# Projection piece ahead of the values in each head's TensorE program

## Chip, cores and metric

The kernel runs on one core of a Trainium2 chip. The metric is the device time of one execution in microseconds; the median of three runs of the kernel before is 606.36 us (606.12 to 608.35).

## What is computed

Images are cut into 64 patches of 28x28 pixels and projected to 128 numbers each; with a class token (65 rows) and 512 text rows they make a sequence of 577 rows for each of four batches. One attention block (8 heads) and one block of eight experts with a gelu follow, each behind a normalisation. Everything is f32. The part around the change is the attention:

```python
q = (x @ Wq).reshape(b, s, H, K)
k = (x @ Wk).reshape(b, s, H, K)
v = (x @ Wv).reshape(b, s, H, D)
scores = jnp.einsum('bqhk,bshk->hbqs', q, k) / np.sqrt(K).astype(np.float32)
scores = jnp.where(scores == 0, jnp.float32(-1000000000.0), scores)
att = jax.nn.softmax(scores, axis=-1)
o = jnp.einsum('hbqs,bshd->bqhd', att, v).reshape(b, s, H * D)
o = o @ Wo + bo
y = o + x
```

The kernel folds `Wo` into `Wv` beforehand (`VO`), so that the product with the values gives a head's share of the output at once.

## The kernel before

The rows are handled in 20 tiles of 128 queries: four batches, each with five tiles (t = 0 to 3 full, t = 4 with 65 rows). Each tile goes through 8 heads, so the attention is one loop of 160 iterations, unrolled, and each engine has its program for it written out by hand, with semaphores between them. Below, "iteration 0 to 7" is the iteration's place in its tile (the head number), and four letters stand for the pieces of TensorE's program.

- **S**, `scores(i + 3)` (L1134): four matmuls, the scores of the head three ahead, into one of two PSUM slots. It waits until VectorE has taken the head two before it out of that slot (`max_done`).
- **T**, `turn(i)` (L1145): five transposes of the probabilities of head i into the PSUM area `PT`, of which there is one. It waits for the exponentials of head i and for ScalarE's copy of the turned head i - 1 (`pt_evac`). Ahead of the transposes stand small matmuls for the routing of the tile before: a transpose of `x3` in iteration 2 (L1167), two matmuls for the logits in iteration 3 (L1173), two for the ranks in iteration 7 (L1179, L1180).
- **V**, `values(i - 1)` (L1159): the product of the turned probabilities of head i - 1 with the values, into PSUM `O`. It waits for `pt_evac` of that head and until VectorE has added head i - 2 to the output rows (`y_done`), because `O` is single too.
- **F**, `fill(*FILL_AT[i])`: a projection piece into PSUM `Q`. `FILL_AT` says which iterations have one: iteration 0 the queries of the next tile (L1104); in the first three batches, for the batch after, iterations 2 and 4 of the tiles t = 0 to 3 a chunk of the keys (L1099) and their iterations 6 and 7 a half of the values (L1113); in the tile t = 4 the halves are in iterations 2 and 3. So a tile has a piece in iterations 0, 2, 4, 6, 7 (t = 0 to 3) or 0, 2, 3 (t = 4), and in the last batch in iteration 0 alone, but for the last tile, which has none. F waits until `Q` is free of the piece before it.

ScalarE's program in iteration i: exponentials of head i + 1 (L449, waits for VectorE's masking of it), copy of the turned head i out of `PT` (L457), then its share of F(i): the queries' or the keys' high half (L427, L419) or the whole half of the values (L441).

VectorE's program in iteration i: in even iterations a reciprocal (L820); `add_head(i - 2)` (L830), which waits for V of head i - 2, the one that TensorE runs in its iteration i - 1; `zero_marks(i + 2)` (L805); a step or two of the routing; `mask_and_max(i + 2)` (L812), which ends with a small read of the accumulator and frees the score slot; then the low half of the piece F(i - 1), for queries (L767) and keys (L787). VectorE has no share in the halves of the values.

SyncE copies the queries crosswise within SBUF once both low halves are there (L351, L352), for the first scores of the next tile. GpSimd does small routing steps.

Of the kernel before, what the change touches and what calls it, by code (L numbers as in the profile page):

```python
# [16 lines left out]
def early_fusion_kernel(  # L17
# [44 lines left out]
    FILL_AT = {}  # L62
# [34 lines left out]
    with ExitStack() as ctx:  # L97
# [599 lines left out]
        def _(dve):  # L697
# [74 lines left out]
            def key_low(b, h):  # L772
                _, region, _ = FILL["keys", b, h // 2]
                half = slice(h % 2 * K, h % 2 * K + K)
                dve.wait_ge(kh_done, h + 1)
                last = nc.vector.tensor_tensor(KHL[b % 2][K:2 * K, h, :], regions[region][half, AT:AT + SP],
                                               KHL[b % 2][0:K, h, :].bitcast(F32), ALU.subtract)
                if h % 2 == 1:
                    last.then_inc(free[region], 1)

            def key_chunk_low(b, pair, c):
                _, region, _ = FILL["chunk", b, pair, c]
                a, z = CHUNKS[c]
                for h in (2 * pair, 2 * pair + 1):
                    half = slice(h % 2 * K, h % 2 * K + K)
                    dve.wait_ge(kh_done, H + (b - 1) * 2 * H + 4 * pair + 2 * c + h % 2 + 1)
                    last = nc.vector.tensor_tensor(KHL[b % 2][K:2 * K, h, a:z], regions[region][half, 0:z - a],  # L787
                                                   KHL[b % 2][0:K, h, a:z].bitcast(F32), ALU.subtract)
                last.then_inc(free[region], 1)
# [237 lines left out]
        def _(pe):  # L1027
# [52 lines left out]
            def released(fill):  # L1080
                if fill[0] == "queries":
                    pe.wait_ge(q_lo, 2 * (fill[1] + 1))
                else:
                    pe.wait_ge(free[FILL[fill][1]], GIVEN[fill])

            def fill(kind, *of):
                _, region, before = FILL[kind, *of]
                to = regions[region]
                if before:
                    released(before)  # L1090
                if kind == "keys":
                    b, pair = of
                    for a, z in CHUNKS:
                        last = nc.tensor.matmul(to[:, AT + a:AT + z], WkS[:, pair * P:(pair + 1) * P], xT_all[:, b, a:z],
                                                start=True, stop=True)
                if kind == "chunk":
                    b, pair, c = of
                    a, z = CHUNKS[c]
                    last = nc.tensor.matmul(to[:, 0:z - a], WkS[:, pair * P:(pair + 1) * P], xT_all[:, b, a:z],  # L1099
                                            start=True, stop=True)  # L1100
                if kind == "queries":
                    b, t = divmod(of[0], NT)
                    for i in range(H // 2):
                        last = nc.tensor.matmul(to[:, i * P:(i + 1) * P], WqS[:, i * P:(i + 1) * P],  # L1104
                                                xT_all[:, b, t * P:(t + 1) * P], start=True, stop=True)
                if kind == "values":
                    b, t = of
                    for c in range(2):
                        last = nc.tensor.matmul(to[:, c * 512:(c + 1) * 512], xT_all[:, b, t * P:(t + 1) * P],
                                                VO[:, c * 512:(c + 1) * 512], start=True, stop=True)  # L1110
                if kind == "half":
                    b, t, c = of
                    last = nc.tensor.matmul(to[:, :], xT_all[:, b, t * P:(t + 1) * P], VO[:, c * 512:(c + 1) * 512],  # L1113
                                            start=True, stop=True)
                last.then_inc(filled, 1)

            def scores(g):
                r, h = divmod(g, H)
                b = r // NT
                if g >= 2:  # L1120
                    pe.wait_ge(max_done, g - 1)
                else:
                    released(LAST_BEFORE[g])
                if h == 0:
                    pe.wait_ge(q_crossed, 32 * (r + 1))
                if h == 0 and r % NT == 0:
                    if b:
                        released(("chunk", b, NX - 1, 1))
                    else:
                        released(("keys", 0, H // 2 - 2))  # L1130
                        released(("keys", 0, H // 2 - 1))
                for a, z in CHUNKS:
                    for part, query in enumerate((QS, QX)):
                        last = nc.tensor.matmul(slots[g % 2][:, AT + a:AT + z], query[:, r % 2, h, :],  # L1134
                                                KHL[b % 2][:, h, a:z], start=(part == 0), stop=(part == 1))
                last.then_inc(scored, 1)

            def turn(g):
                pe.wait_ge(exp_done, g + 1)
                if g >= 1:  # L1140
                    pe.wait_ge(pt_evac, g)
                route(g)
                for t in range(NT):
                    n = P if t < NX else TAIL
                    last = nc.tensor.transpose(PTf[0:n, t * P:(t + 1) * P], prob[:, g % 2, t * P:t * P + n], ident[:, :])  # L1145
                last.then_inc(p_turned, 1)

            def values(g):
                r, h = divmod(g, H)
                b = r // NT  # L1150
                pe.wait_ge(pt_evac, g + 1)
                if g >= 1:
                    pe.wait_ge(y_done, g)
                if h == 0 and r % NT == 0:
                    for region, n in enumerate(VALUES_FREE[b]):
                        pe.wait_ge(free[region], n)
                for t in range(NT):
                    n = P if t < NX else TAIL
                    last = nc.tensor.matmul(O[:, 0:D], pT[0:n, g % 2, t * P:(t + 1) * P],  # L1159
                                            Vt[b % 2][0:n, t, h * D:(h + 1) * D], start=(t == 0), stop=(t == NX))  # L1160
                last.then_inc(pv_done, 1)
# [21 lines left out]
            def route(i):  # L1183
                if due(i, TURN):
                    turn_tile(tile(i, TURN))
                if due(i, ROUTE):
                    route_tile(tile(i, ROUTE))
                if due(i, RANK):
                    rank_tile(tile(i, RANK))
# [8 lines left out]
            for i in range(LAST):  # L1198
                if i + 3 < LAST:
                    scores(i + 3)  # L1200
                turn(i)
                if i >= 1:
                    values(i - 1)
                if i in FILL_AT:
                    fill(*FILL_AT[i])
            values(LAST - 1)
            released(LAST_IN[PREP])
            pe.wait_ge(ld_experts, 16 * 4)
# [81 lines left out]
```

## Time and profile before

| what | value |
|---|---|
| median of 3 runs | 606.36 us |
| the profiled execution's own time | 607.82 us |
| its span, first to last instruction | 605.9 us |
| TensorE busy (matmuls) | 546.0 us, 90% |
| TensorE weight loads | 501.9 us, 83% |
| VectorE busy | 435.1 us, 72% |
| ScalarE busy | 363.3 us, 60% |
| GpSimd busy | 171.3 us, 28% |
| first and last V matmul start | 85.9 us, 509.5 us |

The profiled execution is 1.5 us above the median, and 1.9 us of its time lies outside the span. The loop takes some 424 us of it. In rows of the timeline, a matmul's end is modelled and reaches some tenths of a microsecond over the start of the next matmul, so the pace of TensorE is read from start to start. An engine's idle time stands in square brackets behind a row.

### The profile page before, as it was taken

The page shows a single profiled execution, that of the slowest core. Times are in us where ns is not written, and L with a number is a line of the kernel's source. Part 1 is how long each engine was busy: PE and PEld are TensorE (multiplying, and loading weights), DVE is VectorE, ACT ScalarE, POOL GpSimd, SP SyncE. Part 2 cuts the span into 40 slices and gives each one's busy share as a digit, 9 for nine tenths or more (in the row PEclk, how much of TensorE's full clock was granted, in tenths as well). Part 3 has the DMA queues.
Part 4 walks back from the last instruction along what each step waited for, and adds up shares of the span by engine and source line. Part 5 has one row for each costly group of instructions (what it writes and reads, how often), then busy time and mean ns, then how long its engine had stood idle before and what let it go on. Part 6 is the DMA issues. An engine that isn't in the chain of part 4 may idle for free. (4 is left out here: it accounts for less than half of the span.)

```text
span 605.9 us, 13177 instructions
## 1 busy us (share of the span) xinstructions
PE 546.0 (90%) x4058; PEld 501.9 (83%) x4059; DVE 435.1 (72%) x1258; ACT 363.3 (60%) x852; POOL 171.3 (28%) x396
## 2 busy tenths in 40 slices
PE   3897699999999999999999999999999996188983
PEld 3895469999989998998999999999999995077882
DVE  2412677988978988888798897878888885356662
ACT  3103457766767767777676776677767763145551
POOL 3101000023133223223223323313332334524333
PEclk9556899999999999999999999999999998579998
DMA  9809499510110110110011011011101100031000
GB/s 265 186 2 308 104 276 273 136 36 6 37 40 6 36 41 5 35 40 20 22 40 41 2 39 40 3 40 41 27 15 38 41 6 7 16 98 35 20 25 6
DMA packets 38298, 37.18 MB, mean 61 GB/s; under 512 B 2965, under 2 KB 32383, under 8 KB 38108
## 3 DMA queue, kind: packets, MB, share of 16 engines
q1 hardware_dynamic: 33820, 32.07, 21.4%
q0 software_dynamic: 1728, 3.02, 1.7%
q10 hardware_dynamic: 2688, 1.32, 0.9%
q8 instruction: 32, 0.52, 0.3%
q14 instruction: 30, 0.25, 0.1%
HBM read 12.90 MB, written 13.60 MB: 44 GB/s over the span
## 5 line engine op out<-in xcount | busy, mean ns | idle before, releaser
L1159 PE MATMUL O<-V,stage 128*128 128x128 f32 (+1 forms) x1600 | 205.9, 276 | 0.8 <-DVE y_row L830 0.8
L1159 PEld LDWEIGHTS O<-V,stage 128*128 128x128 f32 (+1 forms) x1600 | 191.1, 192 | 2.2 <-issue 1.8
L457 ACT ACTIVATE stage<-PT 128x640 f32<-128x640 f32 x160 | 112.1, 700 | 22.6 <-PE PT L1145 21.8
L449 ACT ACTIVATE prob<-stage,rmax 128x577 f32<-128x577 f32 x160 | 123.6, 772 | 3.3 <-DVE rmax L812 2.3
L805 DVE TENSOR_SCALAR stage<-SL 128x577 f32<-128x577 f32 x160 | 119.7, 748 | 4.7 <-PE SL L1134 4.4
L812 DVE CUSTOM_DVE_ANT_0 stage<-SL,stage 128x577 f32<-128x577 f32 x160 | 120.6, 753 | 1.1
L1134 PE MATMUL SL<-KHL,QS 128*128 128x290 f32 x320 | 117.1, 380 | 4.4 <-issue 4.3
L1145 PE MATMUL PT<-ident,prob 128*128 128x128 f32 (+1 forms) x800 | 115.3, 275 | 0.9
L830 DVE SCALAR_TENSOR_TENSOR y_row<-O,rden,y_row 128x128 f32<-128x128 f32 x160 | 56.1, 351 | 63.5 <-PE O L1159 57.7
L1145 PEld LDWEIGHTS PT<-ident,prob 128*128 128x128 f32 (+1 forms) x800 | 93.0, 142 | 3.3 <-issue 3.3
L1134 PE MATMUL SL<-KHL,QX 128*128 128x290 f32 x320 | 90.9, 298 | 0.0
L1134 PEld LDWEIGHTS SL<-KHL,QS 128*128 128x128 f32 x320 | 61.0, 191 | 15.9 <-issue 9.7
L609 POOL TENSOR_TENSOR spread<-stat,eps 128x1 f32<-128x1 f32 x40 | 7.6, 190 | 221.1 <-DVE stat L846 221.1
L1134 PEld LDWEIGHTS SL<-KHL,QX 128*128 128x128 f32 x320 | 61.2, 191 | 8.2 <-issue 7.4
L441 ACT ACTIVATE V<-Q 128x512 f32<-128x512 f32 x33 | 19.7, 598 | 48.9 <-PE Q L1113 48.9
L532 ACT ACTIVATE V<-SL,xT_all 128x128 f32<-128x128 f32 x100 | 28.5, 368 | 22.3 <-PE SL L1231 22.3
L427 ACT ACTIVATE QS<-Q 64x512 fp32r<-64x512 f32 x40 | 23.7, 593 | 22.3 <-PE Q L1104 21.8
L688 POOL DMA_INDIRECT out_dram<-y_row,idx x25 | 24.9, 995 | 42.0 <-DVE y_row L984 41.2
L1231 PE MATMUL SL<-y_row,xT_all 128*128 128x128 f32 x200 | 30.6, 300 | 5.7 <-DVE xT_all L994 3.9
L1113 PE MATMUL Q<-VO,xT_all 128*128 128x512 f32 x66 | 34.7, 607 | 0.0
L1231 PEld LDWEIGHTS SL<-y_row,xT_all 128*128 128x128 f32 x200 | 26.3, 205 | 9.6 <-DVE xT_all L994 8.4
L419 ACT ACTIVATE KHL<-Q 64x290 fp32r<-64x290 f32 (+1 forms) x48 | 19.5, 407 | 21.0 <-PE Q L1099 20.4
(162 smaller groups left out, 701.1 us busy)
## 6 DMA issues: line engine op xcount, KB each, us to landing
QX<-QS SPq DMA_DIRECT2D x40, 256.0 KB, 3.7
rows_by_expert<-blank SPq DMA_DIRECT2D x8, 1254.0 KB, 13.6
stage<-in_x_dram SPq DMA_DIRECT2D x12, 196.0 KB
stage<-in_L_ffn_W_dram SPq DMA_DIRECT2D x1, 2048.0 KB, 8.6
stage<-in_L_tok_W_dram SPq DMA_DIRECT2D x1, 1176.0 KB, 5.3
V<-rows_by_expert SPq DMA_DIRECT2D x17, 66.0 KB, 1.9
h_row<-in_txt_dram ACTq DMA_DIRECT2D x4, 256.0 KB, 12.7
V<-in_L_attn_Wv_dram SPq DMA_DIRECT2D x1, 512.0 KB, 6.7
```

Source lines behind the costliest of these rows:

```text
L449: nc.scalar.activation(prob[:, g % 2, :], score[:, g % 2, :], ACT.Exp, bias=rmax[:, g % 2:g % 2 + 1], scale=-1.0, accum_out=den[:, g % 4:g ...
L457: nc.scalar.activation(pT[:, g % 2, :], PTf[:, 0:NT * P], ACT.Copy).then_inc(pt_evac, 1)
L532: last = nc.scalar.activation(hidT[:, s, c * P:(c + 1) * P], SL[:, s, c * P:(c + 1) * P], ACT.Gelu, bias=w1[:, s, FF + c:FF + c + 1])
L688: nc.gpsimd.indirect_dma_start(out=out_rows, out_offset=bass.IndirectOffsetOnAxis(ap=idx[:, s:s + 1], axis=0), in_=yo[:, s, :], in_offset= ...
L805: nc.vector.tensor_scalar(zero_mark[:, :], slots[g % 2][:, AT:AT + S], 0.0, -1e9 * K ** 0.5, ALU.is_equal, ALU.mult).then_inc(z_done, 1)
L812: nc.vector.tensor_tensor_reduce(score[:, g % 2, :], slots[g % 2][:, AT:AT + S], zero_mark[:, :], -(K ** -0.5), 3e38, ALU.add, ALU.min, rm ...
L830: nc.vector.scalar_tensor_tensor(out=y_row[:, r, :], in0=O[:, 0:D], scalar=rden[:, g % 4:g % 4 + 1], in1=y_row[:, r, :], op0=ALU.mult, op1 ...
L1113: last = nc.tensor.matmul(to[:, :], xT_all[:, b, t * P:(t + 1) * P], VO[:, c * 512:(c + 1) * 512], start=True, stop=True)
L1134: last = nc.tensor.matmul(slots[g % 2][:, AT + a:AT + z], query[:, r % 2, h, :], KHL[b % 2][:, h, a:z], start=(part == 0), stop=(part == 1))
L1145: last = nc.tensor.transpose(PTf[0:n, t * P:(t + 1) * P], prob[:, g % 2, t * P:t * P + n], ident[:, :])
L1159: last = nc.tensor.matmul(O[:, 0:D], pT[0:n, g % 2, t * P:(t + 1) * P], Vt[b % 2][0:n, t, h * D:(h + 1) * D], start=(t == 0), stop=(t == NX))
L1231: last = nc.tensor.matmul(SL[:, s, c * P:(c + 1) * P], w1[:, s, c * P:(c + 1) * P], fT[:, s, :], start=True, stop=True)
```

## The change

In the body of TensorE's loop the call of `fill` moves from behind `values` to ahead of it. No other engine's program changes, and no instruction is added or taken away.

```diff
@@ -1199,10 +1199,10 @@
                 if i + 3 < LAST:
                     scores(i + 3)
                 turn(i)
+                if i in FILL_AT:
+                    fill(*FILL_AT[i])
                 if i >= 1:
                     values(i - 1)
-                if i in FILL_AT:
-                    fill(*FILL_AT[i])
             values(LAST - 1)
```

## Rows read from the trace of the kernel before

**Rows 1.** The page's head: engines' busy time, and the granted clock in 40 slices.

```profile
PE 546.0 (90%) x4058; PEld 501.9 (83%) x4059; DVE 435.1 (72%) x1258; ACT 363.3 (60%) x852; POOL 171.3 (28%) x396
PEclk9556899999999999999999999999999998579998
```

**Rows 2.** One tile's stretch: length, busy of PE, PEld, DVE, ACT, POOL, granted clock, DMA.

```profile
200.00:222.20 22.20, 22.04 (x175) 20.44 (x174) 18.76 (x55) 16.07 (x38) 6.72 (x17) 1.00 0.11 28
```

**Rows 3.** Waits of the whole span: who for whom, us in total, times, longest.

```profile
DVE y_row L830 <- PE O L1159: 57.7, 79, 1.4
...
PEld PT L1167 <- issue: 5.1, 17, 0.3
...
PEld PT L1145 <- issue: 3.3, 12, 0.3
```

**Rows 4.** Timeline, iterations 4 to 6 of a tile with all pieces: start, length, engine, line.

```profile
202.89 1.28 PE L1159 MATMUL O<-V,stage 128*128 128x128 f32 x10
...
204.01 0.65 PE L1099 MATMUL Q<-xT_all,WkS 128*128 128x288 f32 x2
...
204.70 0.84 ACT L419 ACTIVATE KHL<-Q 64x288 fp32r<-64x288 f32 x2 [0.90 <-PE Q L1099]
...
205.58 1.28 PE L1159 MATMUL O<-V,stage 128*128 128x128 f32 x10
...
206.17 0.08 DVE L812 DVE_READ_ACCUMULATOR2_ANT rmax<- 128x1 f32 x1
...
206.60 0.71 ACT L457 ACTIVATE stage<-PT 128x640 f32<-128x640 f32 x1
...
207.10 0.29 PE L1134 MATMUL SL<-KHL,QX 128*128 128x288 f32 x1
...
207.42 0.53 PEld L1145 LDWEIGHTS PT<-ident,prob 128*128 128x128 f32 x5 [0.27 <-issue]
...
209.18 1.02 PE L1113 MATMUL Q<-VO,xT_all 128*128 128x512 f32 x2
...
209.29 0.08 DVE L812 DVE_READ_ACCUMULATOR2_ANT rmax<- 128x1 f32 x1
```

**Rows 5.** Timeline, iterations 0 to 2 of the tile behind it.

```profile
214.38 1.28 PE L1159 MATMUL O<-V,stage 128*128 128x128 f32 x10
...
215.49 1.06 PE L1104 MATMUL Q<-xT_all,WqS 128*128 128x128 f32 x8
215.69 0.35 DVE L830 SCALAR_TENSOR_TENSOR y_row<-O,rden,y_row 128x128 f32<-128x128 f32 x1 [1.25 <-PE O L1159]
...
217.54 1.41 DVE L767 TENSOR_TENSOR QS<-Q,QS 64x512 fp32r<-64x512 f32 x2
...
218.58 0.70 ACT L457 ACTIVATE stage<-PT 128x640 f32<-128x640 f32 x1
...
219.24 0.35 DVE L830 SCALAR_TENSOR_TENSOR y_row<-O,rden,y_row 128x128 f32<-128x128 f32 x1
219.38 0.30 PE L1167 MATMUL PT<-ident,x 128*128 128x128 f32 x1
...
219.52 0.71 PE L1145 MATMUL PT<-ident,prob 128*128 128x128 f32 x5
...
220.07 1.28 PE L1159 MATMUL O<-V,stage 128*128 128x128 f32 x10
...
221.04 0.08 DVE L812 DVE_READ_ACCUMULATOR2_ANT rmax<- 128x1 f32 x1
```

**Rows 6.** Timeline in the last batch, iterations 2 and 3: a score slot freed late.

```profile
418.20 1.28 PE L1159 MATMUL O<-V,stage 128*128 128x128 f32 x10
...
419.17 0.08 DVE L812 DVE_READ_ACCUMULATOR2_ANT rmax<- 128x1 f32 x1
...
419.30 0.40 PE L1134 MATMUL SL<-KHL,QS 128*128 128x290 f32 x1
419.54 0.30 PE L1134 MATMUL SL<-KHL,QX 128*128 128x290 f32 x1
```

## The prediction, made before the changed kernel was run

> **What bounds the kernel now.** The page comes first. TensorE is busy 90% of the span, VectorE 72%, ScalarE 60%; the granted clock stands at 9 (full) in every slice of the loop [rows 1]. In one tile of it TensorE is busy 22.04 of 22.20 us, VectorE 18.76, ScalarE 16.07 [rows 2]. So TensorE's stream bounds the loop and the change takes nothing from it: it can pay or cost only through the gaps, and a TensorE without gaps would run the same matmuls in the same time. The list of waits says which gaps there are. TensorE's weight loads stand idle 17 times for 5.1 us ahead of L1167 (iteration 2) and 12 times for 3.3 us ahead of T (iteration 6); VectorE waits for V 79 times, 57.7 us [rows 3]. The timeline then says what the gaps wait for, and how much room there is on VectorE.
>
> In iteration 4 the key chunk F stands behind V (204.01). ScalarE has copied the turned head and idles 0.90 us for it, starts its part at 204.70, does the next exponentials, and so its next copy out of `PT` runs 206.60 to 207.31. T wants to start right behind the start of the last score matmul (207.10), but its weights are loaded at 207.42, behind a gap of 0.27 [rows 4]. The same happens behind F(0): ScalarE's copy ends at 219.28 and L1167 starts at 219.38 [rows 5]. These are ScalarE's delays, and their cause is that the piece comes late.
>
> **Lengths that the sum uses.** Two V in a row start 2.69 apart with a chunk between them (202.89, 205.58); the chunk is 0.65 long with 0.16 of overlap, so 0.49 of stream, which leaves 2.20 for S, T and V. V is 1.11 of stream and then F(0) starts (214.38, 215.49). F(0) is 1.06 - 0.16 = 0.90, a half of the values 1.02 - 0.16 = 0.86 [rows 4, 5]. The transpose L1167 adds 0.14 (219.38 to 219.52) [rows 5].
>
> **Part 1, what goes.** With F ahead of V, F's matmuls are done 1.11 us earlier, next to the copy out of `PT` on ScalarE. In iteration 4 ScalarE can start on the chunk at 204.70 - 0.90 = 203.80 (F(4)'s matmuls then end at 202.89 + 0.65 = 203.54) [rows 4], in iteration 0 on the queries right behind its copy too, about 1.1 earlier. Both are more than the 0.27 by which its copy is late. The gap behind F(0) is what the way from V to V over two iterations has too much: 220.07 - 214.38 = 5.69, less 2 x 2.20, 0.90 and 0.14, so 0.25 [rows 5], in 18 tiles (the first tile's F(0) has no V ahead of it and stays where it was); the one behind F(4) is 0.27 in 12 tiles. Gain: 18 x 0.25 + 12 x 0.27 = 7.7 us.
>
> **Part 2, what comes: VectorE's chain behind V(7).** V now ends later by the length of its F, and VectorE's iteration begins with `add_head`, which waits for V. In iteration 0 the V that slips is that of head 7, by 0.90. Behind it VectorE has an unbroken chain: add at 215.69, two heads' maskings with the low half of the queries (217.54, 1.41 long) between them, and the second masking's read ends at 221.12. V(7)'s shown end is 214.38 + 1.28 = 215.66, its stream's end 0.16 before that. So the chain is 0.16 + (221.12 - 215.66) = 5.62 us long [rows 5]. The next S needs its end. How fast S starts then is seen where it waited before: read over at 419.25, first score matmul shown at 419.30, the second at 419.54. S and T share 2.20 - 1.11 = 1.09 us among nine matmuls, so one of S's is some 0.13 of stream, and the first really began at 419.41 or so: 0.16 to 0.17 behind the read; I take 0.17. That fits V before it (418.20 + 1.11 = 419.31, 0.1 of delay) [rows 6]. Chain and restart: 5.79 us.
>
> What TensorE has in the same time, from the end of V(7)'s stream to that S: now F(0) 0.90, an iteration 2.20, S, L1167, T, V 2.34 and F(2), in all 5.44 + F(2). So before it covered the chain where there is an F(2) (5.93), and nearly where there is none (0.1 of wait). After the change F(0) lies ahead of V(7), and F(2) ahead of the last V, still inside: 4.54 + F(2). The wait is 5.79 less that:
> - F(2) a key chunk, 11 tiles (t = 0 to 3 of the first three batches without the very first): 5.79 - 5.03 = 0.76, together 8.4.
> - F(2) a half of values, 3 tiles: 5.79 - 5.40 = 0.39, together 1.2.
> - no F(2), 4 tiles of the last batch: 5.79 - 4.54 = 1.25, less the 0.1 that is waited now, together 4.6.
>
> Cost: 14.2 us. The wait may show in two places: V of iteration 2 also waits for an add (219.59 now [rows 5], 0.9 later relative to V), and that part lies inside the same sum, as S is later still. F(2) has to wait for the low queries too, 0.1 or so, also inside. Other work behind the moved F: SyncE's crossing of the queries is 0.8 later than now against TensorE, but has until iteration 5, three iterations; GpSimd's steps hang on VectorE's routing steps and have iterations of room.
>
> **Part 3, V(3) behind F(4).** It slips by 0.49. From its shown end (202.89 + 1.28 = 204.17) to the read's end at 206.25 are 2.08 us, now hidden by the chunk behind V. Afterwards: 0.16 + 2.08 + 0.17 = 2.41 against an iteration of 2.20, so 0.21 of wait. The next read ends 3.12 later (209.37, with the low keys in between), against 2.20 + 0.86 = 3.06: 0.06 more [rows 4]. Then VectorE, with no low half to do, waits for V again. 12 tiles x 0.27 = 3.2 us. Where VectorE is still late from part 2 it just reaches V(3), by the length of its iterations 3 and 4, so I add nothing for it; if it doesn't, up to 0.5 per tile comes on top, 6 us.
>
> **Part 4, F(6), F(7) and F(3).** V slips by 0.86 there, but VectorE has no low half to do behind these, and waits over a microsecond for V now [rows 5]: nothing, and if that cover were gone, it would be counted in part 2 already.
>
> **Sum.** -7.7 + 14.2 + 3.2 = +9.7 us, and the profiled execution's 607.8 becomes 617.5. The median lies 1.5 under it: **616.0 us**, 1.6% slower.
>
> Bounds: without the 0.17 of restart at 18 + 24 waits, 7 us less, 608.9. With part 3's addition 622.0.
>
> The Trainium skill ("Perfetto Trace Analysis", Identifying the Most-Contended Engine) says to find the engine with the highest occupancy and to close its gaps. Read so, the 8 us of gaps on TensorE are the whole matter and the sum is part 1 alone. The row speaks against it: VectorE is at 85% in the tile [rows 2] and yet owns the longest chain over two and a half iterations, because the low halves come in lumps.
>
> **Rivals.** (a) *Only ScalarE's delays count*: VectorE takes the later V within its waits. For it: 57.7 us of waits for V [rows 3], 1.25 just ahead of the chain [rows 5]. Against: that wait lies ahead of the chain and not within it, so it can't shorten it. It decides when the chain behind V(7) is at most 5.03, or 4.54 in the last batch. Then part 1 alone holds: 606.4 - 7.7 = 598.7 us. This is the other side, faster.
>
> (b) *Gain and loss cancel*: the chain costs only what part 1 gives, as would be with restarts of nothing and a shorter masking: 606 to 609 us.
>
> (c) *VectorE stays late into iteration 5*, so that parts 2 and 3 add up: 616.0 + 6 = 622 us.
>
> (d) *The clock falls in the new waits.* The granted clock is 1.00 in the tile with gaps of 0.25 and 0.27 [rows 2]; the new ones are up to 1.25. An iteration at 1.2 in place of 2.4 GHz costs 2.2 us more; once per tile in 18 tiles gives 40 us, 655 us. The Trainium skill ("TensorE: Matmul & The Clock Gate", A second HAM failure mode: psum-queue depth-cycling) tells of a kernel whose frequent short pauses between groups of matmuls made the clock go to and fro. By that the trace of before should show it already, with 30 such pauses; it doesn't.
>
> **Chances.** My forecast 0.70; (a) 0.12; (b) 0.10; (c) 0.07; (d) 0.01. The range goes from 606.0, which takes in (b), to 620.5, short of (c): it leaves out (a), (c) and (d), 2 in 10. The forecast's own range is 609 to 620.5. About 0.5% is what a measurement of this kernel can tell from no change. Faster by more than that is (a), 0.12; within it (b), 0.10; slower the rest, 0.78.
>
> **What would show it.** Part 1: no idle weight loads ahead of L1167 and of T in iteration 6, ScalarE's waits for F shorter. Part 2: VectorE's wait list for V smaller in total, and a new wait of S on `rmax` (or of V on `y_row`) in iterations 2 and 3, about 0.8 in most tiles and 1.25 in the last batch. Part 3: iterations 6 and 7 with waits of S of 0.2 and 0.06. The clock stays full. It would be wrong if VectorE's chain behind V(7) ran shorter than 5.46 us from V's shown end, or if S waits nowhere for VectorE longer than now.

## The result, and the profile after

| | before | after |
|---|---|---|
| median us, runs taken on the same chip | 607.18 (606.12 to 608.35) | 616.84 (616.35 to 617.64) |
| ratio after to before | | 1.0157 (95% interval 1.0136 to 1.0178) |
| the profiled execution's own time / span | 607.82 / 605.9 | 617.64 / 615.7 |
| first to last V matmul | 85.9 to 509.5, 423.6 long | 86.0 to 519.2, 433.2 long |

The change makes the kernel 1.6% slower. The forecast was 616.0 us, its range 606.0 to 620.5. All of the 9.6 us lie in the loop, as the last line of the table shows.

The page of the kernel after, head and clock (to be held against [rows 1]):

```profile
PE 553.5 (90%) x4058; PEld 504.8 (82%) x4059; DVE 435.7 (71%) x1258; ACT 370.5 (60%) x852; POOL 171.2 (28%) x396
...
PEclk9556899999999999999999999999999999569998
```

A tile's stretch, columns as in [rows 2]:

```profile
200.00:222.69 22.69, 22.60 (x174) 20.69 (x174) 18.84 (x55) 16.49 (x38) 6.71 (x17) 1.00 0.11 27
```

A tile now takes 22.69 us where it took 22.2, VectorE's work in it is the same, and the clock is still full. TensorE shows as busy as before though it waits more. The shown ends of matmuls reach over the start of the next one, which fills short gaps, and a group that stands at a wait is shown longer (below, V with 1.35 in place of 1.28 and the chunk with 0.76 in place of 0.65). So the share of busy time hides the waits.

The waits of the kernel after, to be held against [rows 3]:

```profile
DVE y_row L830 <- PE O L1159: 67.4, 96, 1.6
...
PEld O L1159 <- issue: 22.2, 73, 0.9
ACT prob L449 <- DVE rmax L812: 18.6, 42, 1.5
...
PEld SL L1134 <- DVE rmax L812: 4.8, 18, 0.3
...
ACT QS L427 <- PE Q L1104: 3.6, 19, 0.2
...
PE O L1159 <- DVE y_row L830: 2.9, 5, 0.7
```

The idle weight loads ahead of L1167 (5.1 us) and of T (3.3 us) are gone from the list, and ScalarE waits 3.6 us in 19 times for the queries where it waited 21.8 us in 19 times. VectorE's waits for V have grown, from 57.7 to 67.4 us. In their place ScalarE waits for VectorE's masking (18.6 us), and V's weights stand idle 73 times. These 22.2 us are more than twice what the loop got longer, so most of them are no loss: where F stands ahead of V, the weights of V can stand idle while F's matmuls still run. What is lost has to be read from the starts of V, in the timeline of iterations 0 to 2 of a tile and the first score matmul behind them (columns as in [rows 4]; to be held against [rows 5]):

```profile
217.34 1.28 PE L1159 MATMUL O<-V,stage 128*128 128x128 f32 x10
...
218.66 0.35 DVE L830 SCALAR_TENSOR_TENSOR y_row<-O,rden,y_row 128x128 f32<-128x128 f32 x1 [1.27 <-PE O L1159]
...
220.51 1.41 DVE L767 TENSOR_TENSOR QS<-Q,QS 64x512 fp32r<-64x512 f32 x2
...
221.97 0.30 PEld L1099 LDWEIGHTS Q<-xT_all,WkS 128*128 128x128 f32 x2 [0.19 <-DVE QS L767]
221.97 0.76 PE L1099 MATMUL Q<-xT_all,WkS 128*128 128x290 f32 x2
...
222.21 0.35 DVE L830 SCALAR_TENSOR_TENSOR y_row<-O,rden,y_row 128x128 f32<-128x128 f32 x1
...
222.70 1.35 PE L1159 MATMUL O<-V,stage 128*128 128x128 f32 x10
...
224.01 0.08 DVE L812 DVE_READ_ACCUMULATOR2_ANT rmax<- 128x1 f32 x1
...
224.14 0.19 PEld L1134 LDWEIGHTS SL<-KHL,QS 128*128 128x128 f32 x1 [0.28 <-DVE rmax L812]
224.14 0.40 PE L1134 MATMUL SL<-KHL,QS 128*128 128x290 f32 x1
```

V(7) is shown to end at 217.34 + 1.28 = 218.62, and the read that frees the score slot ends at 224.09: 5.47 us, where it was 5.46. VectorE's chain has the same length; the work that TensorE has beside it is 0.90 shorter. On the way it waits three times: F(2) for the low queries (221.92), V(1) for the add that ends at 222.56, S for the read at 224.09. V starts 222.70 - 217.34 = 5.36 later, with 0.07 more before its stream begins (1.35 against 1.28), so 5.43; less two iterations (4.40), 0.14 and 0.49, the wait so far is 0.40. V's stream then ends at 222.77 + 1.11 = 223.88 and S's begins at 224.25 by the same reckoning as in [rows 6]: 0.37 more. In all 0.77, forecast 0.76.

The same place in the last batch, where no F(2) helps to cover the chain:

```profile
440.01 1.28 PE L1159 MATMUL O<-V,stage 128*128 128x128 f32 x10
...
445.37 1.35 PE L1159 MATMUL O<-V,stage 128*128 128x128 f32 x10 [0.70 <-DVE y_row L830]
...
446.67 0.08 DVE L812 DVE_READ_ACCUMULATOR2_ANT rmax<- 128x1 f32 x1
...
446.81 0.40 PE L1134 MATMUL SL<-KHL,QS 128*128 128x290 f32 x1
```

V(1) comes 5.36 + 0.07 behind V(7), less 4.40 and 0.14, so it waits 0.89; S waits 0.36 more. In all 1.25, as forecast.

Iterations 4 to 7 of the tile above: the first and the last V, VectorE's add of head 3, and each read that frees a slot with the first score matmul behind it:

```profile
228.19 1.27 PE L1159 MATMUL O<-V,stage 128*128 128x128 f32 x10
...
229.12 0.08 DVE L812 DVE_READ_ACCUMULATOR2_ANT rmax<- 128x1 f32 x1
...
229.25 0.40 PE L1134 MATMUL SL<-KHL,QS 128*128 128x290 f32 x1
...
229.50 0.35 DVE L830 SCALAR_TENSOR_TENSOR y_row<-O,rden,y_row 128x128 f32<-128x128 f32 x1 [0.30 <-PE O L1159]
...
231.46 0.08 DVE L812 DVE_READ_ACCUMULATOR2_ANT rmax<- 128x1 f32 x1
...
231.59 0.40 PE L1134 MATMUL SL<-KHL,QS 128*128 128x290 f32 x1
...
234.58 0.08 DVE L812 DVE_READ_ACCUMULATOR2_ANT rmax<- 128x1 f32 x1
...
234.72 0.40 PE L1134 MATMUL SL<-KHL,QS 128*128 128x290 f32 x1
...
236.97 1.28 PE L1159 MATMUL O<-V,stage 128*128 128x128 f32 x10
```

Each of these S begins 0.05 or 0.06 behind the end of a read: TensorE goes at VectorE's pace. From V(3) to V(6) it takes 8.78 us, of which three iterations are 6.60, F(6) and F(7) 1.72, and the rank matmuls 0.2; 0.26 is waited, forecast 0.27 (0.21 and 0.06). The places differ a little: 0.06, 0.12 and 0.07 in iterations 5, 6 and 7.

The whole loop can be checked in the same way, by kinds of tile. The lengths, in us, run from the start of one V(7) to the next:

| tiles | before | after | longer by | forecast |
|---|---|---|---|---|
| all pieces (11) | 22.24 | 22.70 | 0.46 | 0.51 = 0.76 + 0.27 - 0.25 - 0.27 |
| t = 4 of the first three batches (3) | 21.17 | 21.34 | 0.17 | 0.14 = 0.39 - 0.25 |
| last batch, t = 0 to 2 (3) | 19.60 | 20.50 | 0.90 | 0.90 = 1.25 - 0.1 - 0.25 |

The tile t = 3 of the last batch is 0.92 longer too, if the 0.90 of F(0) is added that falls out of it with the move. Two of the eleven differ: they are longer by 0.65 and 0.70.

### The profile page after: what moved, and what is told of

Same layout as the page of the kernel before. It is cut to its first block and busy times, and to the rows that moved or that the text cites. A ratio compares the mean times of both kernels' runs of the same rounds, so it can differ in the third digit from the quotient of the medians.

```text
span 615.7 us, 13177 instructions
## 1 busy us (share of the span) xinstructions
PE 553.5 (90%) x4058; PEld 504.8 (82%) x4059; DVE 435.7 (71%) x1258; ACT 370.5 (60%) x852; POOL 171.2 (28%) x396
## 5 line engine op out<-in xcount | busy, mean ns | idle before, releaser
L1159 PEld LDWEIGHTS O<-V,stage 128*128 128x128 f32 (+1 forms) x1600 | 194.4, 191 | 26.1 <-issue 22.2
L449 ACT ACTIVATE prob<-stage,rmax 128x577 f32<-128x577 f32 x160 | 124.4, 778 | 21.5 <-DVE rmax L812 18.6
L1134 PE MATMUL SL<-KHL,QS 128*128 128x290 f32 x320 | 105.7, 344 | 5.7 <-issue 4.3
L830 DVE SCALAR_TENSOR_TENSOR y_row<-O,rden,y_row 128x128 f32<-128x128 f32 x160 | 56.1, 351 | 72.7 <-PE O L1159 67.4
L1054 PE MATMUL Q<-stage 84*128 84x128 f32 x112 | 26.8, 418 | 5.4 <-DMA stage<-in_x_dram 5.4
L1054 PEld LDWEIGHTS Q<-stage 84*128 84x128 f32 x112 | 26.5, 313 | 5.6 <-issue 5.6
L449 ACT ACTIVATION_READ_ACCUMULATOR prob<-stage,rmax 128x1 f32 x160 | 30.3, 189 | 0.0
```

Of the source, the lines that this page charges most:

```text
L449: nc.scalar.activation(prob[:, g % 2, :], score[:, g % 2, :], ACT.Exp, bias=rmax[:, g % 2:g % 2 + 1], scale=-1.0, accum_out=den[:, g % 4:g ...
L830: nc.vector.scalar_tensor_tensor(out=y_row[:, r, :], in0=O[:, 0:D], scalar=rden[:, g % 4:g % 4 + 1], in1=y_row[:, r, :], op0=ALU.mult, op1 ...
L1054: last = nc.tensor.matmul(Q[:, 0:B * NPATCH].rearrange("p (g w) -> p g w", w=GRID)[:, rows, :], WtT[:, j, :], Xv[:, rows, :, j], start=(j ...
```

## Experiments

The runs are named e1 to e10 in the order in which they were made. Each ratio is to runs of the kernel before on the same chip. The kernel before took 608.3 us beside e1 to e4, 609.4 beside e5 to e8 and 608.3 beside e9 and e10, so times are compared by their ratio to it. "Loop" is the time from the start of the first V to the start of the last in the profiled execution, 423.6 before and 433.2 after. What lies outside the loop took 183 to 186 us in these executions, so ratio and loop can disagree by some 2 us; where a sum is checked, the loop is used.

### e1: only the queries' piece ahead of V

```diff
+                early = i in FILL_AT and FILL_AT[i][0] == "queries"
+                if early:
+                    fill(*FILL_AT[i])
                 if i >= 1:
                     values(i - 1)
-                if i in FILL_AT:
+                if i in FILL_AT and not early:
                     fill(*FILL_AT[i])
```

> Edit: only the queries' piece F(0) stands ahead of V; chunks and halves stay behind V as in the kernel before. Theory 1 (VectorE's chain behind V(7)): nearly the whole loss is here. Gain behind F(0) 18 x 0.25 = 4.5, cost of the chain 14.2, the gap at iteration 6 stays as it was: 607.2 - 4.5 + 14.2 = 616.9 us, as slow as the changed kernel (616.84). Theory 2 (the loss comes from every piece, by its length; queries are 18 x 0.90 = 16 of some 53 us of moved pieces): a third of 9.7, about 610.4 us.

Measured: 621.6 us, ratio 1.0218 (1.0193 to 1.0243), loop 436.8. Theory 2 falls: the queries' piece alone carries the whole loss. It even costs 13.3 us where the whole change costs 9.6, and that theory 1 had not said. The timeline of iteration 2 says why:

```profile
224.03 0.35 DVE L830 SCALAR_TENSOR_TENSOR y_row<-O,rden,y_row 128x128 f32<-128x128 f32 x1
...
224.53 1.35 PE L1159 MATMUL O<-V,stage 128*128 128x128 f32 x10 [0.68 <-DVE y_row L830]
...
225.72 0.65 PE L1099 MATMUL Q<-xT_all,WkS 128*128 128x290 f32 x2
225.83 0.08 DVE L812 DVE_READ_ACCUMULATOR2_ANT rmax<- 128x1 f32 x1
```

V(1) waits for the add of the head before it, which stands in the same chain behind the low queries. V waits first, and the chunk F(2) comes behind it: V starts at 224.53 + 0.07, and from there V and F(2) are 1.60 long, up to 226.2, when the read (225.91) has long ended. So the add sets the pace, not the read. Counted from V(7)'s stream (219.17) to here, V starts 5.43 later (0.07 included), 0.89 more than 4.40 + 0.14. In the changed kernel F(2) stands ahead of V and lies in that wait. So a tile loses 0.89 here in place of 0.77 with a chunk in iteration 2, and in place of 0.39 with a half: 11 x 0.12 + 3 x 0.5 = 2.8 us, most of the 3.6 that the loops differ by. Of the rest, 0.4 is in the first tile.

### e2: everything but the queries ahead of V

```diff
+                early = i in FILL_AT and FILL_AT[i][0] != "queries"
```

(the rest as above)

> Edit: chunks and halves ahead of V, the queries' piece behind it as before. Theory 1: the 0.27 at iteration 6 goes in 12 tiles (3.2) and comes back as waits of S of 0.21 and 0.06 in iterations 6 and 7 (3.2): 607.2 us, the same as before. Theory 2 (by length): two thirds of 9.7, about 613.6 us.

Measured: 609.4 us, ratio 1.0022 (1.0007 to 1.0037), loop 425.8. Gain and loss nearly cancel, as theory 1 has it, and theory 2 (613.6 us, 1.011) falls. But the loop is 2.2 longer, and the loss sits elsewhere than expected:

```profile
220.74 1.28 PE L1159 MATMUL O<-V,stage 128*128 128x128 f32 x10
...
225.80 1.27 PE L1159 MATMUL O<-V,stage 128*128 128x128 f32 x10
...
227.07 0.08 DVE L812 DVE_READ_ACCUMULATOR2_ANT rmax<- 128x1 f32 x1
...
227.21 0.40 PE L1134 MATMUL SL<-KHL,QS 128*128 128x290 f32 x1
...
PE SL L1134 <- DMA QX<-QS: 0.9, 1, 0.9
```

V(3)'s stream ends at 225.80 + 1.11 = 226.91, and S's begins at 227.31: 0.40 of wait in iteration 5. The chain goes from V(1) (shown end 222.02) over the low keys of F(2) to the read at 227.15, 5.13 us, and with 0.16 and 0.17 it is 5.46 against TensorE's 2.20 + 0.17 + 2.20 + 0.49 = 5.06. So there is a third chain of the same kind, behind V(1), which F(2) behind V(1) had covered. It had no term in the prediction; in the changed kernel most of it lies in the 0.77 that TensorE is set back already, and 0.06 is left in iteration 5. With 0.40 lost and the gap of 0.27 gained, a tile with all pieces is 0.12 longer than before, 1.3 us in eleven tiles. Another 0.8 is lost in the first tile, where the first scores of the next tile wait 0.9 for SyncE's crossing of the queries (last row, from the list of waits).

### e3 and e4: the chain made shorter, with the change and without

```diff
+                m = P if r < 2 else 8
                 nc.vector.tensor_tensor(
-                    QS[K:2 * K, r % 2, par::2, :],
+                    QS[K:2 * K, r % 2, par::2, 0:m],
```

(both operands are cut in the same way)

> Edit: changed kernel, but VectorE's low half of the queries covers 8 of 128 columns from the third tile's queries on, so its two operations of 0.69 shrink to some 0.13 each; the chain behind V(7) is 1.1 shorter, 4.7 in place of 5.79. The rest of the low half isn't computed. Theory 1: the waits in iterations 2 and 3 go, but for 0.1 in four tiles; what remains is the gain of 7.7 and part 3's cost of 3.2: 607.2 - 7.7 + 3.2 + 0.5 = 603.2 us, faster than before. Theory 3 (the later V costs through the O and y_row handshake or through PSUM traffic of the piece, not through VectorE's load): stays at about 616.

> Edit: kernel before with the same shortened low half (8 of 128 columns; the rest isn't computed). Theory 1: the chain was covered by F(0) behind V(7), so almost nothing: only the 0.1 of wait in four tiles goes, 606.8 us. Theory 3: also 607. A theory in which VectorE's load bounds the kernel before: 1.1 x 18 = 20 us less, 587 us.

Measured: with the change 606.22 us, ratio 0.9966 (0.9953 to 0.9979), loop 421.3; without it 607.55 us, ratio 0.9992 (0.9978 to 1.0006), loop 422.7. The rest of the low half is left out. Two rows of the run with the change:

```profile
217.66 0.41 DVE L768 TENSOR_TENSOR QS<-Q,QS 64x32 fp32r<-64x32 f32 x2
...
PE SL L1135 <- DMA QX<-QS: 0.8, 1, 0.8
```

With 1.0 us less in VectorE's chain (the pair of low operations is shown 0.41 long, not 1.41), the change is worth 1.4 us of loop in the other direction; with the full chain it costs 9.6. And the same microsecond taken from the kernel before gives 0.9 in the loop, of 18 that VectorE no longer works. That shows the cause: the loss is this chain against this cover. It is not VectorE's load, which costs nothing in the kernel before, nor the handshake over `O`, nor the piece's writing beside ScalarE's reading, which are the same with the short chain. The run with the change was expected to give 603.2 us; it fell 2 us short. About 0.8 of that is in the first tile, where the scores of the next tile again wait for the crossing of the queries (second row). Most of the rest is the chain behind V(1) in the tiles with all pieces: 0.41 is waited in iteration 5, where 0.27 was expected for part 3.

### e7: the chain made longer, without the change

```diff
+        twice = sb("twice", [P, H // 2, P], F32R)
...
+                if par == 0:
+                    nc.vector.tensor_tensor(
+                        twice[K:2 * K, :, :],
+                        regions[region][K * par:K * par + K, 0:H // 2 * P].rearrange("p (i m) -> p i m", m=P),
+                        QS[0:K, r % 2, par::2, :].bitcast(F32), ALU.subtract)
                 nc.vector.tensor_tensor(
                     QS[K:2 * K, r % 2, par::2, :],
```

> Edit: kernel before, with one more operation of 0.7 us on VectorE in each queries' low half (written to a buffer that nobody reads). Theory 1 with the wait that the first batch of runs showed (V in iteration 2 waits for an add whose chain from the end of V(7) is 4.30 long): 4.30 + 0.72 = 5.02 against 4.31 of TensorE and a gap of 0.25 that is there already: 0.46 more in 18 tiles, 8.3, and 0.3 for S in four tiles, 1.1: 9.4 us more than the kernel before, ratio 1.0155, as much as the change itself. Theory of a free VectorE (it is busy 72%): no change.

Measured: 616.93 us, ratio 1.0126 (1.0103 to 1.0148), loop 431.3. So one operation of 0.69 us more per tile, on an engine that is 72% busy, costs 7.7 us in a kernel bound by TensorE. The trace has V wait in iteration 2:

```profile
220.85 0.69 DVE L769 TENSOR_TENSOR twice<-Q,QS 64x512 fp32r<-64x512 f32 x1
221.45 1.40 DVE L773 TENSOR_TENSOR QS<-Q,QS 64x512 fp32r<-64x512 f32 x2
...
223.14 0.35 DVE L836 SCALAR_TENSOR_TENSOR y_row<-O,rden,y_row 128x128 f32<-128x128 f32 x1
...
223.61 1.19 PEld L1165 LDWEIGHTS O<-V,stage 128*128 128x128 f32 x10 [0.31 <-issue]
...
223.64 1.35 PE L1165 MATMUL O<-V,stage 128*128 128x128 f32 x10
```

From V(7) (217.68) to here it is 5.96, with 0.07 6.03, less 4.40, 0.90 and 0.14: 0.59, which is 0.34 over the 0.25 of [rows 5]. 0.46 was expected, with a chain 0.72 longer; but the next operation starts 0.60 behind the start of the new one (220.85, 221.45), so the chain is 0.60 longer, and that is the difference. Over the loop, V(1) gives 6.0 in 18 tiles, S 0.8 in three tiles of the last batch, and the first tile, which the expected sum had left out, another 1.0: 7.8 us.

### e5 and e6: ScalarE's share of a piece one place later, without the change and with it

```diff
                     exponentials(i + 1)
-                evacuate(i)
-                kind, *of = FILL_AT.get(i, ("none",))
+                kind, *of = FILL_AT.get(i - 1, ("none",))
...
                 if kind == "half":
                     half_values(*of)
+                evacuate(i)
                 route(i)
```

> Edit: TensorE as in the kernel before (F behind V); ScalarE does its share of F(i) one place later, behind the exponentials of head i + 2 and ahead of the copy of the turned head i + 1, where before it stood ahead of those exponentials. Theory 1: ScalarE no longer idles for F, its copy out of PT is in time, so the gaps of 0.25 (18 tiles) and 0.27 (12 tiles) go; V isn't delayed, so VectorE's chains stay covered, but for the four tiles of the last batch, where 0.25 of cover goes with the gap. 7.7 - 1.0 = 6.7 us less than the kernel before, ratio 0.989. Rival: the gaps have another cause than ScalarE's order; then no change.

> Edit: the changed kernel with the same move on ScalarE. Theory 1: ScalarE was in time already, and VectorE's chains bound it; no difference to the changed kernel, ratio to before 1.016. Rival (what bounds the changed kernel is on ScalarE too): faster than the changed kernel by some microseconds.

Measured: without the change 605.4 us, ratio 0.9929 (0.9912 to 0.9946), loop 421.6; with it 620.72 us, ratio 1.0177 (1.0155 to 1.0198), loop 436.2, no better than the changed kernel. Its loop is even 3.0 longer, where no difference was expected: 1.5 in the first two tiles, where TensorE waits 1.6 for the crossing, and some 0.1 per tile in iteration 7, whose cause is open. So the gap behind F(0) was ScalarE's, and can be had without touching TensorE's order (twelve tiles are 0.26 shorter); and what binds the changed kernel isn't on ScalarE. But of the expected gain of 6.7 us the loop shows 2.0, and the ratio 4.3. The gap of iteration 6 is still there, one piece further on:

```profile
228.11 0.71 PE L1145 MATMUL PT<-ident,prob 128*128 128x128 f32 x5
...
228.38 0.35 DVE L830 SCALAR_TENSOR_TENSOR y_row<-O,rden,y_row 128x128 f32<-128x128 f32 x1
...
228.84 1.19 PEld L1159 LDWEIGHTS O<-V,stage 128*128 128x128 f32 x10 [0.27 <-issue]
...
228.87 1.35 PE L1159 MATMUL O<-V,stage 128*128 128x128 f32 x10
```

T is in time, but V starts 0.14 behind the end of the add (228.73), which stands behind the low keys. Two waits of nearly equal length lay behind each other, and the list of waits of the kernel before has only the first. The second could be read from its timeline, in the tile of [rows 4]:

```profile
207.49 0.35 DVE L830 SCALAR_TENSOR_TENSOR y_row<-O,rden,y_row 128x128 f32<-128x128 f32 x1
...
208.03 1.31 PE L1159 MATMUL O<-V,stage 128*128 128x128 f32 x10
```

The add ends at 207.84, so by the 0.14 above V could not start before 207.98, and it started at 208.03. In the first two tiles S of iteration 5 also came 1.06 and 0.66 late; 0.8 and 0.5 of that is TensorE waiting for the crossing of the queries.

### e9 and e10: as e5, with F(6) alone ahead of V

```diff
+                early = i in FILL_AT and FILL_AT[i][0] == "half" and i % H == 6
```

(on top of e5; the second run keeps ScalarE's old place for iteration 0 of the first two tiles)

> Edit: e5 (ScalarE's share of a piece one place later) and on TensorE only F(6), the first half of the values in the tiles t = 0 to 3, ahead of V. In e5 the gap ahead of T in iteration 6 was gone, but V stood in front of an equal gap of 0.26: V(5) waits for an add that stands behind the low keys on VectorE. Theory: F(6) fills that gap and costs nothing, as VectorE has no low half behind V(5): 12 x 0.26 = 3.1 us less than e5, ratio to before about 0.988. Rival: V(5) later by 0.6 makes VectorE late for S in iteration 7; then as e5, 0.993.

> Edit: e9, but in iterations 0 of the first two tiles ScalarE does the queries at their old place. In e5 the scores of the second and third tile waited 0.8 and 0.5 for the crossing transfer of the queries (S 1.06 and 0.66 late in iteration 5), whose issue had slipped in front of large writes of blank rows. Theory: 1.7 us less than e9, ratio about 0.985. Rival: the wait comes from the transfers alone, wherever ScalarE stands: as e9.

Measured: 602.67 us, ratio 0.990 (0.9878 to 0.9923), loop 419.4; and 602.19 us, ratio 0.9897 (0.987 to 0.9924), loop 417.8. Both are faster than both kernels of this study. F(6) in front of V(5) takes the place of its wait and gives 2.2 us of loop, where 3.1 was expected: from the third tile on the tiles with all pieces are 0.28 shorter, as expected, but the first tile is 0.5 longer, at the same wait for the crossing. The second step shows its 1.6 us in the loop of the profiled execution, but the two ratios can't be told apart, so its worth stays open.

### e8: only the halves ahead of V

```diff
+                early = i in FILL_AT and FILL_AT[i][0] == "half"
```

> Edit: only the halves of the values F(6), F(7) (in the tile t = 4 F(2), F(3)) ahead of V. Part 4 of the prediction: VectorE has no low half behind these and waits for V anyway, ScalarE has room: no difference to the kernel before, ratio 1.000. Rival (each late V costs something): up to 24 x 0.2 = 5 us.

Measured: 608.05 us, ratio 0.9976 (0.9961 to 0.9992), loop 424.3. The ratio lies a quarter of a per cent under 1, but the loop is 0.7 longer, so this shows no gain. From the third tile on the tiles keep their length within 0.06 us: VectorE waits 58.6 us for V in place of 57.7, and V(5), for which it waited 0.01, is now waited for 0.82. The loss of 1.0 us sits in the first two tiles, where TensorE waits 0.8 for the crossing. So Part 4 holds for the later V itself.

## Why the prediction held, point by point

The mechanism held, and the sum was no luck of cancelling errors: the table by kinds of tile agrees with it within 0.05 us per tile, but for two tiles of 18. What the prediction had wrong lies beside the sum.

**Part 1, what goes** (7.7 us): the gaps ahead of L1167 and of T in iteration 6 are gone from the list of waits, and the e5 run shows by itself that ScalarE's lateness made the first. The gain of the second (3.2 us) was sized as if nothing stood behind it. It does: in e5 V(5) waits for its add by nearly the same time. In the changed kernel this doesn't show, since F(6) stands in that place, as e9 confirms by itself. What F(4) ahead of V would give with F(6) left behind it was not run.

**Part 2, VectorE's chain behind V(7)** (14.2 us): held. The chain is 5.47 long where 5.46 was read, a tile with a chunk waits 0.77 where 0.76 was worked out, one of the last batch 1.25 where 1.25 was, and shortening or lengthening the chain moves the time as it should, in sign too. One statement in it was too quick: that V's wait for the add "lies inside the same sum". That is true only while F(2) stands ahead of V(1), as here; with F(2) behind it V's wait is the longer one, 0.89, and e1, expected at the changed kernel's time, came out with a loop 3.6 us longer, 2.8 of it for this. SyncE's crossing of the queries, which the prediction gave three iterations of room, is waited for nowhere in the changed kernel; but in e2, e3, e5, e6, e8 and e9 TensorE waits 0.8 to 1.8 us for it in the first two tiles, which no expectation but e10's had counted.

**Part 3, V(3) behind F(4)** (3.2 us): the size held (0.26 against 0.27), the places not quite. The chain behind V(1), found in the e2 run, was not thought of. It brings 0.06 of the wait forward to iteration 5, and so iteration 6 has less.

**Part 4, no cost for the halves**: held, by the e8 run, but its reason was too broad. The wait of over a microsecond for V in [rows 5] is the one for V(7), and V(6) has one like it; for V(5) VectorE waited 0.01 (its add at 209.38 comes right behind the read that ends at 209.37). There the cover is VectorE's next wait, not this one.

**The signs**: one of them was wrong. VectorE's waits for V were to become smaller in total, and they grew from 57.7 to 67.4 us. They had to: the loop is 9.6 us longer and VectorE's work is the same (435.1 and 435.7 us busy), so it stands idle for as much more. The new waits of V and S in iterations 2 and 3, which the forecast named as well, are there with the sizes that it gave.

**The sum** was +9.7 against a loop that is 9.6 longer and spans that differ by 9.8. The median came out at 616.84 where 616.0 was forecast; nearly all of the 0.84 is the distance between profiled execution and median, which is 0.8 after and was taken as 1.5.

**The rivals.** (a) fell: VectorE's 57.7 us of waits for V grew to 67.4, and shortened nothing, as they lie ahead of the chains. The Trainium skill ("Perfetto Trace Analysis", Identifying the Most-Contended Engine) says to optimise the engine with the highest occupancy first, and to judge TensorE by the busy share of its weight loads in place of that of its matmuls. By these it is TensorE here too (92% of the tile, from [rows 2]). Its gaps were rightly the matter, but moving its order closed two kinds of gap and made larger ones. (b), 606 to 609 us, fell: the lowest of the four times after is 616.35. (c) fell: VectorE reaches V(3) in time (at 229.50 it has waited 0.30 for it), and the sum of iterations 5 to 7 is 0.26. (d) fell: the clock is 1.00 in the tile with waits of 0.37 and 0.40, and in the last batch with waits of 0.89 (the stretch 440 to 480 us), so the to and fro that the Trainium skill tells of ("TensorE: Matmul & The Clock Gate", A second HAM failure mode: psum-queue depth-cycling) doesn't appear at pauses of this length.

## What to carry to other kernels

When two pieces of an in-order program change places, look at the one that slips: which engine starts its next work on it, how long is the unbroken chain behind it to the point where the first engine needs its result, and what lay in between as cover. An engine that is busy 72% of the time, and waits for the first in half of its iterations, can still own that chain, if its extra work comes in lumps; its waits ahead of the lump are no slack. And a gap that is closed may stand in front of an equal one: before its gain is counted, look for the next wait of each instruction behind it.

## What the runs showed of the hardware

TensorE's score matmuls start 0.05 behind the end of VectorE's freeing read (229.20 to 229.25), but by the distances from V to V the stream begins only some 0.16 behind it; a V starts 0.14 behind the add that it waits for (222.56 to 222.70) and its stream 0.07 later still. In a loop with 42 such places that is 7 us, and the forecast would have been 609 without it. Not expected was how exactly a chain of twelve operations on VectorE keeps its length when all around it is moved: 5.46 or 5.47 us in 16 of the 18 tiles, before and after, and 5.82 in the same two tiles both times, where VectorE stands 0.35 longer ahead of its second add; why is not known. Two operations of VectorE in a row overlap a little: one shown 0.69 long delays the next by 0.60 (e7).
